# Eight instead of sixteen heads written to DRAM for the stacked operands, second-half tables loaded behind the stacks, x loaded in two transfers

### Which function is being tuned?

```python
# attention block: 16 heads of size 8, 8 retrieval values, the block sees all 512 tokens
xn = _ln(x, g1, b1)
q = _lin(xn, Wq, bq).reshape(b, n, H, HD) / np.sqrt(HD)
k = _lin(xn, Wk, bk).reshape(b, n, H, HD)
score = softmax(einsum('bihd,bjhd->bhij', q, k))
v = _lin(xn, Wv, bv).reshape(b, n, R, HD)
out = einsum('bhij,bjrd->bihrd', score, v)
comp = softmax(concat([qv, out]) @ Ws.T + bs, axis=3)
out = res + _lin((comp * out).sum(axis=3).reshape(b, n, DIM), Wf, bf)
out = out + _lin(relu(_lin(_ln(out, g2, b2), Wr1, br1)), Wr2, br2)
# then a layernorm, two layers of local attention (8 heads of 64, window 64)
# with a gated MLP, and a last layernorm
```

### Which lines change?

The features of q and k are ordered in two halves, heads 0 to 7 on partitions 0 to 63 and heads 8 to 15 on 64 to 127, through the order of the weight columns, the biases and the 0/1 matrices. With that, `spill` takes partitions 64 to 127 alone, and the scratch holds eight heads. The former `load_search` is split: `load_under` (two small transfers) stays early, `load_rest` (320 KB of weights and 256 KB of broadcast rows) is issued once the last stacks have landed. x comes in two transfers, and each half of the first layernorm waits for its own. All five ORDERS lists are written anew: the spill of k precedes that of q, the first projection precedes the turn of the second half of x, the stacks of k are read before those of q; heat, banks and the order of many later operations differ too.

```diff
+def feature(h, d):
+    return (H // 2) * (HD * (h // (H // 2)) + d) + h % (H // 2)
...
     "SP": """
-        x_load load_wqk load_spread.0 load_mirror load_values load_sums load_spread.1 load_search spill.0 spill.1 stack.0.2
-        stack.1.2 stack.1.3 stack.0.3 load_layers.0.0 load_layers.0.1 load_layers.0.2 load_layers.0.3 load_layers.0.4
+        x_load.0 x_load.1 load_wqk load_spread.0 load_mirror load_values load_sums load_spread.1 spill.1 load_under spill.0
+        stack.1.2 stack.1.3 stack.0.3 stack.0.2 load_rest load_layers.0.0 load_layers.0.1 load_layers.0.2 load_layers.0.3
...
+    add(("load_rest",), "SP", [("stack", a, QUADS - 1) for a in range(2)])
...
-        scratch = nc.dram_tensor("parts_scratch", [2, ROWS // HD, HD, H, S], BF16, kind="Internal").ap()
+        scratch = nc.dram_tensor("parts_scratch", [2, ROWS // HD, HD, H // 2, S], BF16, kind="Internal").ap()
...
-            "load_search": [(rows[:, 0:4 * D], t["rows"][0:4 * D].partition_broadcast(P)), (w_all[:, 2 * D:], t["w_all"][:, 2 * D:7 * D]),
-                            *[(stack(ks[BLOCK * r + MAX_ROW:BLOCK * r + MAX_ROW + MAX_ROWS, SPREAD:, :]), t["under"])
-                              for r in range(2)]]}
+            "load_under": [(stack(ks[BLOCK * r + MAX_ROW:BLOCK * r + MAX_ROW + MAX_ROWS, SPREAD:, :]), t["under"]) for r in range(2)]}
+        rest_loads = [(w_all[:, 2 * D:], t["w_all"][:, 2 * D:7 * D]), (rows[:, 0:4 * D], t["rows"][0:4 * D].partition_broadcast(P))]
...
                     elif kind == "x_load":
-                        sp.dma_start(x_in[:, :, :], t["x"].rearrange("(t p) d -> p t d", p=P)).then_inc(s, 16)
+                        part, = ix
+                        here = slice(part * T // 2, (part + 1) * T // 2)
+                        sp.dma_start(x_in[:, here, :], t["x"].rearrange("(t p) d -> p t d", p=P)[:, here, :]).then_inc(s, 16)
...
                             sp.dma_start(places.rearrange("u d h n -> (d h) u n"),
-                                         parts[:, a, c, :].unsqueeze(1).broadcast_to([P, count, S])).then_inc(s, 16)
+                                         parts[P // 2:P, a, c, :].unsqueeze(1).broadcast_to([P // 2, count, S])).then_inc(s, 16)
...
                             sp.dma_start(stack((ks if a else qs)[here, 2 * g:2 * g + 2, :]),
-                                         scratch[a, :, :, h:h + 2, :].rearrange("c d h n -> (c d) (h n)")).then_inc(s, 16)
+                                         scratch[a, :, :, h - H // 2:h - H // 2 + 2, :].rearrange("c d h n -> (c d) (h n)")).then_inc(s, 16)
```

More of the change, by code:

```diff
@@ L69 @@
     "PE": """
[L70 to L73, removed]
@@ L97 @@
[L97 to L101, removed]
+        x_turn.0+3@0 proj.1.0+3@1 x_turn.1@0 proj.0.0@2 proj.1.1+2@3 proj.0.1@0 spread.1.1.0+1@1 spread.0.1.0@4 qv_fold@5
@@ new lines @@
+        spread.0.1.1@0 spread.0.0.0@3 spread.1.1.1@2 spread.1.0.0@5 spread.2.1.1@0 spread.0.0.1@4 max.0.0@23 spread.2.0.0@1
+        spread.2.1.0@0 max.1.0@45 spread.3.1.0@6 spread.3.0.0@0 max.2.0@23 spread.3.0.1@1 spread.3.1.1@0 max.1.1@45
+        spread.1.0.1@6 max.3.0@01 gturn.0.0@2 v_proj@3 st.0.0@45 max.3.1+1@01 spread.2.0.1@2 gturn.1.0@6 max.2.1@45 st.1.0@23
+        max.0.1@01 pv.0.0@6 st.3.0@23 max.5.0@45 pv.1.0@6 max.4.0@23 st.2.0@01 max.6.0@45 pv.3.0@6 max.7.0@23 gturn.1.1@0
+        gturn.2.0@1 pv.2.0@6 st.5.0@45 max.1.2@01 gturn.0.1@2 out_turn@3 gturn.3.0@6 st.4.0@45 pv.5.0@2 max.4.1@01 st.6.0@45
@@ new lines @@
+        max.0.2@23 pv.4.0@6 st.7.0@01 max.6.1@45 pv.6.0@7 max.5.1@23 st.0.1@01 max.2.2@45 pv.7.0@6 st.1.1@23 max.3.2@01
+        gturn.2.1@7 pv.0.1@6 st.3.1@23 max.7.1@45 max.5.2@01 pv.1.1@7 st.2.1@23 max.4.2@45 gturn.0.2@6 pv.3.1@7 gturn.3.1@2
+        out_back@3 st.4.1@01 max.7.2@67 max.1.3@45 gturn.1.2@2 pv.2.1@3 st.6.1@01 max.6.2@67 gturn.2.2@2 pv.4.1@3 st.7.1@01
+        st.5.1@45 max.0.3@67 pv.6.1@2 pv.7.1@0 st.1.2@45 max.5.3@67 pv.5.1@1 att_turn.0@0 st.0.2@45 st.2.2@67 max.3.3@01
+        gturn.0.3@3 pv.1.2@2 wf.0@4 st.4.2@01 max.4.3@67 gturn.3.2@3 pv.2.2@5 pv.0.2@4 st.5.2@23 max.7.3@67 st.3.2@01 pv.4.2@5
@@ new lines @@
+        pv.5.2@2 n2_turn.0@3 st.7.2@45 max.2.3@67 pv.3.2@0 att_turn.1@1 m1.0.1@2 m1.0.0@3 st.6.2@45 st.0.3@67 wf.1@1 m2.0@3
+        pv.7.2@2 pv.6.2@1 gturn.1.3@0 pv.0.3@3 n2_turn.1@1 h_turn.0.0@2 st.1.3@67 max.6.3@45 m1.1.0@1 m1.1.1@3 qk.0.0.1@2
+        qk.0.0.0@1 m2.1@0 st.3.3@45 gturn.2.3@3 pv.1.3@0 st.4.3@67 st.2.3@23 gturn.3.3@4 pv.3.3@5 pv.4.3@4 st.6.3@23
+        h_turn.0.1@1 pv.2.3@6 att_turn.2@7 qk.0.1.0@1 wf.2@0 st.5.3@23 st.7.3@67 pv.6.3@4 pv.5.3@0 pv.7.3@6 qkT.0.0.1@7
+        n2_turn.2@1 qk.0.1.1@0 qkT.0.0.0@6 m1.2.0@1 v.0.0@7 m1.2.1@6 s.0.0@45 m2.2@1 v.0.1@7 pT.0.0.0@6 qkT.0.1.0@1 att_turn.3@4
@@ new lines @@
+        pT.0.0.1@5 h_turn.0.2@6 wf.3@4 o.0.0.0@2 o.0.0.1@3 qk.0.2.0@6 n2_turn.3@2 qk.0.2.1@0 m1.3.1@1 m1.3.0@3 qkT.0.1.1@7
+        oT.0.0@2 m2.3@1 s.0.1@67 wo.0.0@1 v.0.2@3 h_turn.0.3@2 shift.0.0@1 qkT.0.2.0@5 pT.0.1.0@4 qk.0.3.0@2 qk.0.3.1@0
+        pT.0.1.1@4 n_turn.0.0@1 o.0.1.0@6 qkT.0.2.1@7 mg.0.0.2@1 mg.0.0.1@5 mg.0.0.0@2 o.0.1.1@4 s.0.2@67 oT.0.1@4 ma.0.0.1@2
+        ma.0.0.2@1 v.0.3@5 ma.0.0.0@4 wo.0.1@0 mlp2.0.0@4 shift.0.1@1 qkT.0.3.0@0 h_turn.1.0@4 qkT.0.3.1@3 pT.0.2.0@2 pT.0.2.1@6
@@ new lines @@
+        qk.1.0.1@4 n_turn.0.1@7 s.0.3@01 o.0.2.0@6 o.0.2.1@5 mg.0.1.1@7 qk.1.0.0@3 pT.0.3.1@2 oT.0.2@6 mg.0.1.0@5 mg.0.1.2@0
+        pT.0.3.0@1 wo.0.2@6 o.0.3.1@2 o.0.3.0@1 shift.0.2@4 ma.0.1.1@2 ma.0.1.0@5 oT.0.3@1 ma.0.1.2@0 v.1.0@6 wo.0.3@7
+        n_turn.0.2@5 mlp2.0.1@2 qkT.1.0.1@4 mg.0.2.0@5 mg.0.2.1@3 mg.0.2.2@2 h_turn.1.1@7 shift.0.3@1 ma.0.2.1@0 ma.0.2.0@5
+        ma.0.2.2@3 qk.1.1.0@7 qkT.1.0.0@0 mlp2.0.2@2 n_turn.0.3@3 qk.1.1.1@1 mg.0.3.0@0 mg.0.3.2@3 s.1.0@45 h_turn.1.2@0
+        mg.0.3.1@2 v.1.1@3 ma.0.3.2@0 ma.0.3.1@2 ma.0.3.0@7 qk.1.2.1@6 qk.1.2.0@2 mlp2.0.3@7 pT.1.0.0@0 qkT.1.1.0@1 h_turn.1.3@7
@@ new lines @@
+        pT.1.0.1@4 qkT.1.1.1@5 qk.1.3.0@0 o.1.0.0@7 o.1.0.1@1 s.1.1@45 qkT.1.2.1@2 oT.1.0@1 qk.1.3.1@3 v.1.2@2 wo.1.0@1
+        qkT.1.2.0@6 pT.1.1.1@7 shift.1.0@0 pT.1.1.0@1 s.1.2@45 o.1.1.1@2 o.1.1.0@1 qkT.1.3.0@3 v.1.3@6 pT.1.2.0@7 qkT.1.3.1@1
+        oT.1.1@3 pT.1.2.1@2 n_turn.1.0@0 s.1.3@45 o.1.2.0@1 o.1.2.1@0 wo.1.1@2 mg.1.0.1@0 pT.1.3.0@3 shift.1.1@2 pT.1.3.1@4
+        oT.1.2@1 o.1.3.0@3 o.1.3.1@5 wo.1.2@1 oT.1.3@3 mg.1.0.2@2 shift.1.2@0 n_turn.1.1@1 mg.1.0.0@4 wo.1.3@5 mg.1.1.0@1
+        ma.1.0.1@3 mg.1.1.1@2 shift.1.3@4 ma.1.0.0@5 n_turn.1.2@1 ma.1.0.2@2 ma.1.1.1@0 ma.1.1.0@6 mg.1.1.2@7 mg.1.2.0@1
@@ L102 @@
+        mg.1.2.2@5 mg.1.2.1@2 mlp2.1.0@3 n_turn.1.3@1 ma.1.2.2@5 ma.1.1.2@4 ma.1.2.0@0 ma.1.2.1@7 mg.1.3.2@6 mg.1.3.1@1
+        mg.1.3.0@5 mlp2.1.1@4 ma.1.3.1@6 ma.1.3.0@7 ma.1.3.2@5 mlp2.1.2@4 mlp2.1.3@5
     """,
     "ACT": """
-        load_ident warm load_cols x_feat.0 x_feat.1 hi.1.0 hi.0.0 hi.0.1 hi.1.1 mid.0.0 mid.1.0 mid.1.1 mid.0.1 lay_k.0.1
-        lay_k.0.0 lay_k.1.1 lay_q_end.2.0 qv_take lay_k.1.0 lay_k.2.1 lay_k.2.0 lay_k.3.0 lay_q_end.3.0 lay_k.3.1 lay_q_end.2.1
-        lay_q_end.3.1 gcopy.0.0 probs.0.0 gcopy.1.0 probs.1.0 raw.0.0 probs.3.0 probs.2.0 raw.3.0 gcopy.2.0 raw.1.0 gcopy.0.1
@@ L124 @@
-        wexp.1.3.1 p_feat.1.3.0 keep.1.1 p_feat.1.3.1 o_f.1.2 gelu.1.0.1 o_f.1.3 gelu.1.0.0 n_feat.1.1 keep.1.2 gelu.1.1.1
-        gelu.1.1.2 gelu.1.0.2 n_feat.1.2 keep.1.3 gelu.1.1.0 gelu.1.2.2 gelu.1.2.0 gelu.1.2.1 n_feat.1.3 gelu.1.3.1 gelu.1.3.2
-        gelu.1.3.0
+        load_cols warm load_ident x_feat.0 hi.1.0 x_feat.1 mid.1.0 hi.1.1 hi.0.0 hi.0.1 mid.1.1 mid.0.0 mid.0.1 qv_take
+        lay_k.0.1 lay_k.0.0 lay_k.1.1 lay_k.1.0 lay_k.2.1 lay_k.2.0 lay_q_end.2.0 lay_q_end.3.0 lay_k.3.0 lay_q_end.3.1
@@ new lines @@
+        lay_k.3.1 gcopy.0.0 probs.0.0 lay_q_end.2.1 gcopy.1.0 probs.1.0 raw.0.0 probs.3.0 raw.1.0 probs.2.0 raw.3.0 gcopy.2.0
+        gcopy.1.1 raw.2.0 probs.5.0 gcopy.0.1 gcopy.3.0 probs.4.0 raw.5.0 probs.6.0 raw.4.0 probs.7.0 raw.6.0 probs.0.1 raw.7.0
+        probs.1.1 gcopy.2.1 raw.0.1 probs.3.1 raw.1.1 probs.2.1 gcopy.0.2 lexp.0 raw.3.1 gcopy.3.1 out_copy probs.4.1 gcopy.1.2
+        raw.2.1 probs.6.1 gcopy.2.2 probs.7.1 probs.5.1 raw.7.1 probs.1.2 raw.4.1 raw.6.1 raw.5.1 att_feat.0 probs.0.2 probs.2.2
@@ new lines @@
+        gcopy.0.3 lexp.1 probs.4.2 raw.1.2 raw.2.2 gcopy.3.2 probs.5.2 raw.4.2 raw.0.2 probs.3.2 raw.5.2 n2_feat.0 probs.7.2
+        att_feat.1 relu.0.0 relu.0.1 probs.6.2 probs.0.3 raw.7.2 raw.3.2 raw.6.2 n2_feat.1 raw.0.3 h_feat.0.0 relu.1.0 lexp.2
+        gcopy.1.3 relu.1.1 sq.0.0.1 probs.1.3 sq.0.0.0 gcopy.2.3 probs.3.3 probs.4.3 gcopy.3.3 probs.2.3 h_feat.0.1 probs.6.3
+        raw.1.3 att_feat.2 raw.4.3 raw.2.3 sq.0.1.0 probs.5.3 probs.7.3 raw.6.3 raw.3.3 raw.5.3 raw.7.3 qk_feat.0.0.1 n2_feat.2
@@ new lines @@
+        sq.0.1.1 qk_feat.0.0.0 lexp.3 relu.2.0 v_nat.0.0 relu.2.1 wexp.0.0.0 wexp.0.0.1 p_feat.0.0.0 att_feat.3 p_feat.0.0.1
+        h_feat.0.2 qk_feat.0.1.0 sq.0.2.0 n2_feat.3 v_nat.0.1 relu.3.1 relu.3.0 qk_feat.0.1.1 sq.0.2.1 o_f.0.0 wexp.0.1.0
```

(113 more changed lines are left out.)

51 lines of the change are left out of this document (2 added, 49 removed).

### What does the profiler show before the change?

The page is one execution under the profiler, slowest core; times in us unless marked ns, Lnnn a source line. Parts: engine busy times, 40 slices in busy tenths (PEclk is TensorE's granted clock), DMA queues, the critical chain, the costliest instruction groups (busy, mean ns, idle before and its releaser), DMA issues.

```text
span 182.9 us, 6750 instructions; the slowest of 8 cores (180.7 to 182.9 us)
## 1 busy us (share of the span) xinstructions
PE 173.0 (95%) x2582; PEld 132.5 (72%) x2582; DVE 149.0 (81%) x352; ACT 133.0 (73%) x316; POOL 105.1 (57%) x195
## 2 busy tenths in 40 slices
...
GB/s 119 142 231 216 163 143 105 88 141 175 20 104 85 127 33 51 4 4 4 0 119 70 17 0 67 7 24 9 5 2 63 0 60 4 58 33 4 0 2 57
DMA packets 9435, 11.69 MB, mean 64 GB/s; under 512 B 1550, under 2 KB 6712, under 8 KB 9404
## 3 DMA queue, kind: packets, MB, share of 16 engines
...
...
## 4 chain that ended last, share of the span: by engine, by line
PE 51%; DVE 16%; POOL 10%; DMA 9%; issue 6%; ACT 3%; SPq 2%; POOLq 0%; DVEq 0%
PE pair L657 43%; PE pair L660 8%; DVE work L1025 5%; DMA parts_scratch<-shared 4%; DMA rows<-in_rows 4%; POOL rn L1271 3%; DVE wm L1201 2%; DMA k_stack<-parts_scratch 2%; DVE ss L1180 1%; SPq L1449 1%; POOL rstd L1271 1%; POOL logit L1271 1%; POOL raw L1271 1%; POOL work L1271 1%; ACT wexp L876 1%
## 5 line engine op out<-in xcount | busy, mean ns | idle before, releaser
L1136 DVE TENSOR_REDUCE gm<-pair 128x2 f32<-128x1024 f32 x32 | 37.7, 1216 | 3.6 <-PE pair L657 3.5
L876 ACT ACTIVATE probs<-pair 128x1024 f32<-128x1024 f32 x32 | 32.2, 1025 | 7.9 <-PE pair L657 7.6
L657 PE MATMUL pair<-vt,probs 128*64 128x65 f32 x1024 | 36.4, 224 | 0.4 <-issue 0.4
L657 PEld LDWEIGHTS pair<-vt,probs 128*64 128x64 f32 x1024 | 32.7, 138 | 4.1 <-issue 1.8
L1271 POOL TENSOR_TENSOR rn<-rn,neg_half 128x8 f32<-128x8 f32 x16 | 27.0, 1688 | 1.3
L657 PE MATMUL pair<-wqkv,h_t 128*128 128x512 f32 x48 | 24.8, 602 | 0.0
L1025 DVE TENSOR_TENSOR work<-pair,rot 128x512 f32<-128x512 f32 x32 | 21.3, 680 | 0.1
L876 ACT ACTIVATE wexp<-pair,wm 128x128 f32<-128x128 f32 x64 | 17.8, 381 | 4.2 <-DVE wm L1201 4.0
L1271 POOL TENSOR_TENSOR work<-work,rn 128x512 f32<-128x512 f32 x16 | 16.7, 1045 | 4.6 <-DVE work L1025 3.8
L1345 POOL CAST gb<-gm 128x4 bf16<-128x4 f32 x16 | 3.2, 200 | 20.3 <-DVE gm L1136 20.2
L657 PE MATMUL pair<-rest_k,w 128*114 128x128 f32 (+1 forms) x96 | 14.6, 279 | 0.0
...
## 6 DMA issues: line engine op xcount, KB each, us to landing
...
```

The source lines that it names most:

```text
L657: return pe.matmul(b_out, lhsT, rhs, start=start, stop=stop, skip_group_check=True)
L876: return act.activation(dst, src, fn, **kw)
L1136: m = dve.tensor_reduce(gm[:, i % STEP_BUFFERS, s % 2, :], bank("max", s, k), AX, ALU.max, negate=True)
```

### What were the times without the change?

| what | before |
| --- | --- |
| time, median of 3 runs (lowest to highest) | 185.25 us (185.09 to 185.7) |
| profiled execution: its own time; span of its slowest core | 184.79 us; 182.9 us |
| spans of the eight cores | 180.7 to 182.9 us |
| busy: TensorE matmul, VectorE, ScalarE, GpSimd | 173.0, 149.0, 133.0, 105.1 us |
| transfers into the scratch: two each of | 384, 256 and 128 KB |
| DMA moved | 11.69 MB |

### Did it help?

Change in run time: +1.4%.

| | before | after |
| --- | --- | --- |
| time, median (lowest to highest) | 185.25 us (184.81 to 185.85, 5 runs) | 187.69 us (186.78 to 188.83, 5 runs) |
| ratio after to before, 95% interval | | 1.0141 (1.0099 to 1.0184) |
| profiled execution: its own time; span of its slowest core | 184.79 us; 182.9 us | 186.78 us; 185.0 us |
| spans of the eight cores | 180.7 to 182.9 us | 180.9 to 185.0 us |
| DMA moved | 11.69 MB | 10.90 MB |

The kernel became 1.4% slower where 1.1% faster was forecast. In the profiled execution of the changed kernel the cores of one half of the chip ran longer at a lower mean clock, and the ratio rests on the other four runs; its slowest core had full clock, and the stops shown here are found again in undisturbed runs of the experiments.

A forecast was written before the change was run, and what follows sets the result against it. Transfers were taken to set the first 27 us, TensorE to be busy from 27 to 120 us; 1.47 us of idle time plus 0.5 us at the start, about 2 us off 185.25, gave 183.3 us (181.7 to 185.3 in 8 of 10 cases).

The forecast's parts named there:

- VectorE's wait of 1.47 us for the first stacked operand: VectorE idle before the first stacked operand lands at 26.36 us; should vanish whole, winning 1.47 us and no more.
- The start: VectorE's begin at 4.19 us: half of x lands sooner, fewer loads compete, one more SyncE issue; 0.5 us won.
- an earlier start was to pass through nearly whole: From 27 to 120 us TensorE is busy 91.04 of 93 us at full clock, so little of the gain is lost.
- the faster write into DRAM: Last write of the parts, 6.76 us to land: halving the 1536 KB of writes saves an estimated two or three us.
- The rewritten lists of operations: Local layers: operations ahead of ready ones, a dozen times some 0.3 us, lose 3.6 us: 186.9 us; slower overall 0.14.

### Why was the prediction wrong?

The main cause: TensorE ran out of instructions. Its program comes in blocks of 16 KB over the same DMA engines as the data. Before, the second block fetched in a run started at 26.3 to 28.0 us, as the stacks' transfers ended and ahead of most of the next large loads, and at the same point of TensorE's work on all eight cores. The change ended the stacks sooner and issued 576 KB of tables, 256 KB of scales and 512 KB of rotation tables ahead of that block on seven cores; there it came 0.6 to 3.5 us behind that point. TensorE stood 0.85 to 1.61 us after its 318th matmul on the three cores where the block was latest, and at later blocks on others. The slowest core of the profile lost 3.62 us in three such stops.

Two things tie the stops to the blocks. In all eight kernels run here, on all their 64 cores, the matmul after the 318th never starts sooner than 1.1 us after the second block has ended, and each of the 17 stops over 0.4 us there ends 1.2 to 1.5 us after it. And the large loads alone bring the stop about. In the kernel before, with nothing changed but that scales, rotation tables and mask were released some 2 us sooner, four cores stopped after their 318th matmul, and it was 1.14% slower (0.74 to 1.54%), against 1.41% (0.99 to 1.84%) by the whole change. With only the 576 KB of tables put back ahead of the writes into DRAM, the change cost 0.35% (-0.06 to 0.76%).

- VectorE's wait of 1.47 us for the first stacked operand was to vanish whole. On the core shown it did: 0.18 us are left. But it was read from one core. Before, VectorE had that wait on four cores (1.47, 1.16, 0.44 and 0.42 us) and not on the other four, which ended at 180.7 to 181.3 us; after, the cores without a stop ended at 180.9 to 181.0 us. Taking it away could bring the slowest core to the others, 1.6 us at most, and no core below them. Part of the 1.6 us was no such wait either: two of the four cores waited only 0.4 us and owe more to stops of 0.71 and 0.97 us at a later block, and the slowest core had one of 0.44 us.
- The start, taken at 0.5 us. VectorE began 0.55 us sooner (3.64 for 4.19 us), then waited 0.70 us for the second half of x and 0.47 us for the first weights. The first row maximum ended at 16.4 to 17.2 us before and after, over the eight cores: nothing of this term arrived.
- TensorE was busy and at full clock from 27 to 120 us, so an earlier start was to pass through nearly whole. This is the step that failed. I took an engine without idle time for one that can only be held by operands. It is also held by its own program, and how near it was to that limit stands in no row of busy time; a sign of it stood in the chain of the kernel before, 0.44 us of "issue" at 62.89 us. From 27 to 66 us TensorE fell from 38.38 to 35.38 us busy. I had asked what the faster write into DRAM wins and not what its end sets free.
- The rewritten lists of operations were named as the strongest way to a slower kernel, at 186.9 us. That this lies near the measured 187.69 us is chance; the mechanism was another. With the tables early, the new and the old lists tie (1.0035 and 1.0042 of the time before). With the tables late, the old lists are no better (1.0204, 1.0114 to 1.0293): TensorE then waits up to 4.05 us for the late weights themselves.

What stays open: with the tables early and the local layers' loads held back, the second block was undelayed on all cores, and the kernel still was no faster than before (1.0017, 0.9985 to 1.0050). Five cores stopped at later blocks there (0.5 to 1.4 us each), and TensorE of three began late; which of the two holds the time is not separated. Nor do the stops alone give the times. Summed over the eight cores of one execution each, they were 2.1 us before and 9.5 us after the change, but 7.6 us in that kernel (1.0017) and 6.3 us in the kernel before with the loads released sooner (1.0114). Whether the 1.6 us on the slowest core are to be had with all blocks undelayed was not tried.
